# The mask term of the attention scores on two 64-row array tiles with the transposed mask as weights

## The chip, the cores and the metric

The kernel runs on the 8 cores of one Trainium2 chip, each core with its own eighth of the output. A core has five engines that work side by side, each through its own list of instructions in order: PE (TensorE, matrix products; its weight loads, PEld, are listed apart), DVE (VectorE), ACT (ScalarE), POOL (GpSimd) and SP (SyncE, which here only issues DMAs). They meet at semaphores. The metric is the device time in microseconds of the slowest core, as the median of several executions. Lower is better.

## What is computed

A gated cross-attention block over 128 sequences of 64 tokens of width 128, followed by a product-key expert layer. The change lies in the attention, whose reference is:

```python
Q = (query @ W_q.T).reshape(b, q_len, 16, 8).transpose(0, 2, 1, 3)
K = (keys @ W_k.T).reshape(b, k_len, 16, 8).transpose(0, 2, 1, 3)
V = (values @ W_v.T).reshape(b, k_len, 16, 8).transpose(0, 2, 1, 3)
scores = jnp.einsum('bhqd,bhkd->bhqk', Q, K) * scale
dist = (query_pos[:, :, None] - key_pos[:, None, :]).astype(scores.dtype)
scores = scores - _slopes(16)[None, :, None, None] * dist[:, None, :, :]
scores = jnp.where(mask[:, None, :, :] == 0, -jnp.inf, scores)
m = jnp.max(scores, axis=-1, keepdims=True)
e = jnp.exp(scores - m)
attn = e / (1.0 + jnp.sum(e, axis=-1, keepdims=True))
out = jnp.einsum('bhqk,bhkd->bhqd', attn, V)
```

The query is the layer-normed `x`, keys and values are `ctx_1024`. After it `x + tanh(g_xattn) * out @ W_o.T` is normed over the whole batch, and the expert layer (top 8 of 32 by 32 product keys per head, then gathered experts) follows.

## The kernel before

Every core runs the attention over the whole batch (the norm needs statistics of all of it) and the expert layer for its own 16 sequences. The attention goes in 64 steps. A step `i` is one pair of sequences: 128 partitions are (sequence of the pair, query), and the scores of 16 heads by 64 keys are 1024 columns, in two PSUM banks of 512, 3 and 4. Bank 3 holds heads 0 to 7, bank 4 heads 8 to 15. Four steps make a group; there are 16 groups, and the projections of Q, K and V, the casts, the layer norm and the loads go by group, two or three groups ahead.

All orders are written out by hand: each engine has a `step(k)`, and what an engine does in step k is fixed.

- PE, `step` (L965): `scores(k)`, `values(k-2)`, `attn_wo(k-4)`, `probs_T(k-1)`, `attn_turn(k-3)`, and then one of four group tasks: `project_q` (L861), `project_k` (L869), `project_v` (L878), or the transposes `z_turn` (L889) and `x_turn` (L856).
- DVE, `step` (L1206): maximum over the keys (L1210), two subtractions of it (L1187, one a bank, which release the bank by the semaphore `shifted`), the residual of step k-4 (L1203), the division for step k-2 (L1193 to L1198), and statistics (L1102, L1108, L1144).
- ACT, `step` (L737): a group task (`q_high`, `k_high`, `v_out` L708 with `c_high` L681 and L682, or `x_out`), then the copy of the transposed probabilities of step k-1 (L760), the exponentials of step k (L765) and `attn_out(k-3)` (L721).
- POOL by group (L561): the layer norm's variance and root, normalising, `q_low` (L521), `k_low` (L525), `mask_term(g+1)` (L531) and `c_low(g+3)` (L529).
- SP by group (L422): the context load, the Q and K operands, writes of Q and K to DRAM and back, and every second group a piece of the mask (L342) and of x (L338).

The mask comes in as int32, one row a query: eight pieces of 8 steps, each 128 partitions by 8 by 64, and all of it stays in `maskI`. `mask_term(g)` turns four steps of it into bf16, 0 or -1e30, in `mb` (two buffers). `scores(i)` (L892) then opens each bank with a matmul (L900) whose weights are the 128 by 128 identity `idb` and whose moving operand is `mb[:, t]`, repeated for the 8 heads: 512 columns. It uses all 128 rows of the array, once for bank 3 and once for bank 4. The 16 products of Q and K follow (L906). They use 64 rows each, rows 0 to 63 for the heads of bank 3 and rows 64 to 127 for those of bank 4, in turn. `values` (L928) uses 128 rows and 64 columns of the array.

Of the kernel before, what the change touches and what calls it, by code (L numbers as in the profile page):

```python
# [6 lines left out]
BF16 = mybir.dt.bfloat16  # L7
F16 = mybir.dt.float16
I32 = mybir.dt.int32
U16 = mybir.dt.uint16  # L10
ALU = mybir.AluOpType
# [3 lines left out]
P = 128  # L15
B, S, D = 128, 64, 128
T = B * S // P
# [6 lines left out]
HG = H // NR  # L24
QK_DMAS = 2 * (3 + 3) + 1
XPIECE = 8
FH, NK, K8 = 8, 32, 8
HI, LO = 128, 8
PACK = 4
G4 = 4  # L30
# [16 lines left out]
MASKED = -1.0e30  # L47
# [12 lines left out]
def slope_constants():  # L60

    rest = np.asarray(SLOPES, np.float32) * np.float32(SCORE / POS_SCALE)
    rows = np.zeros((NR, HD, HG), np.float32)
    for part in range(3):
        top = rest.astype(np.float16).astype(np.float32)
        rest = rest - top
        rows[:, 2 * part] = rows[:, 2 * part + 1] = top.reshape(NR, HG)
    return rows.reshape(NR * HD, HG)


def wait(eng, sem, value):

    if value > 0:
        eng.wait_ge(sem, value)
# [30 lines left out]
    return ap.unsqueeze(len(s)).broadcast_to(s + [count])  # L105


def gated_block(nc, x, ctx_T, kpos, mask, g_x, g_f, wq_T, wk_T, wv_T, wo_T, gamma, beta, w_ffn, keys_T,
                key_in_T, key_out, slope_rows, out):
    x_t = x.rearrange("(i c) s d -> (c s) i d", c=2)  # L110
    mask_t = mask.rearrange("(i c) q k -> (c q) i k", c=2)
    out_t = out.rearrange("(i c) s d -> (c s) i d", c=2)


# [5 lines left out]
    with es:  # L120
        def sb(name, shape, dt=F32):
            return es.enter_context(nc.sbuf_tensor(name, shape, dt))[:]

        def sem(name):
            return es.enter_context(nc.semaphore(name))
# [5 lines left out]
        idb = sb("idb", [P, P], BF16)  # L131
# [24 lines left out]
        def carver(area, total, start=0):  # L156
            at = [start]

            def carve(shape, dt=F32):
                n = int(np.prod(shape[1:]))  # L160
                words = n if dt in (F32, I32) else (n + 1) // 2
                v = area[0:shape[0], at[0]:at[0] + words]
                at[0] += (words + 7) // 8 * 8
                assert at[0] <= total, at[0]
                if dt != F32:
                    v = v.bitcast(dt)
                if len(shape) > 2:
                    names = "abcde"[:len(shape) - 1]
                    v = v.rearrange(f"p ({' '.join(names)}) -> p {' '.join(names)}",
                                    **{c: shape[1 + q] for q, c in enumerate(names)})  # L170
                return v
            return carve, at
# [4 lines left out]
        carve, _ = carver(AR, WORDS)  # L177
# [1 line left out]
        WkT = carve([P, D])  # L179
        WvT = carve([P, D])  # L180
        WoT = carve([P, D])
        maskI = carve([P, T, S], I32)
        cT = [carve([P, GT]) for _ in range(2)]
        xnb = [carve([P, G4, D]) for _ in range(2)]
        znb = [carve([P, G4, D]) for _ in range(2)]
        mb = [carve([P, G4, S], BF16) for _ in range(2)]
        xT = carve([P, GT])
        QHL = carve([P, 2, GT], F16)
        KHL = carve([P, 2, GT], F16)
# [20 lines left out]
        zcarve, _ = carver(A32, P * HALF, 2 * FH * D)  # L210
# [11 lines left out]
        carve, at = carver(AR, WORDS)  # L222
# [26 lines left out]
        PS = es.enter_context(nc.psum_tensor("PS", [P, 8, 512], F32))[:]  # L249

        in_pos, in_slope, in_wk, in_w, in_g, in_f, in_e = (
            sem(n) for n in ("in_pos", "in_slope", "in_wk", "in_w", "in_g", "in_f", "in_e"))
        in_m = [sem(f"in_m{n}") for n in range(T // XPIECE)]
        in_x = [sem(f"in_x{n}") for n in range(T // XPIECE)]
        ids, zeros, slopes_in, w_scaled = sem("ids"), sem("zeros"), sem("slopes_in"), sem("w_scaled")
# [11 lines left out]
        mask_ok, scores_ok, max_ok, shifted, probs = (sem(n) for n in ("mask_ok", "scores_ok", "max_ok", "shifted", "probs"))  # L267
# [68 lines left out]
        def _(sp):  # L336
            def load_x(n):
                sp.dma_start(X[:, XPIECE * n:XPIECE * n + XPIECE, :],  # L338
                             x_t[:, XPIECE * n:XPIECE * n + XPIECE, :]).then_inc(in_x[n], 16)

            def load_mask(n):
                sp.dma_start(maskI[:, XPIECE * n:XPIECE * n + XPIECE, :],  # L342
                             mask_t[:, XPIECE * n:XPIECE * n + XPIECE, :]).then_inc(in_m[n], 16)

            def load_ctx(g):
                wait(sp, c_sb, g - 1)
# [54 lines left out]
            sp.dma_start(bn[:, 0:1], gamma.unsqueeze(1)).then_inc(in_g, 16)  # L401
            sp.dma_start(bn[:, 1:2], beta.unsqueeze(1)).then_inc(in_g, 16)
            load_mask(0)
            sp.wait_ge(pos_ok, 1)
            for part in range(2):
# [16 lines left out]
            for g in range(NG):  # L422
                if g + 3 < NG:
                    load_ctx(g + 3)
                if g + 1 < NG:
                    k_operands(g + 1)
                    q_operands(g + 1)
                if g + 2 < NG:
                    q_to_dram(g + 2)
                    k_to_dram(g + 2)  # L430
                if g % 2 == 0 and g // 2 + 1 < T // XPIECE:
                    load_mask(g // 2 + 1)
                    if g // 2 + 3 < T // XPIECE:
                        load_x(g // 2 + 3)
                if g == NG - 2:
                    sp.dma_start(wfn, w_ffn.rearrange("(m p) d -> p m d", p=P)).then_inc(in_f, 16)
                    sp.dma_start(keyT, keys_T).then_inc(in_f, 16)
                    sp.dma_start(kinT, key_in_T).then_inc(in_e, 16)
                    sp.dma_start(kout, key_out.rearrange("(p l) d -> p l d", l=LO)).then_inc(in_e, 16)
# [11 lines left out]
        def _(pool):  # L451
# [79 lines left out]
            def mask_term(g):  # L531
                wait(pool, in_m[G4 * g // XPIECE], 16)
                wait(pool, scores_ok, G4 * (g - 1))
                pool.tensor_scalar(mb[g % 2], maskI[:, G4 * g:G4 * g + G4, :], 0.0, MASKED, ALU.is_equal,
                                   ALU.mult).then_inc(mask_ok, 1)

            pool.wait_ge(ids, 7)
# [5 lines left out]
            for v in Vall:  # L543
                for h2 in range(2):
                    pool.memset(v[64 * h2:64 * h2 + 64, :, h2, HD:HD + 1], 1.0).then_inc(zeros, 1)
            pool.wait_ge(zeros, 2 + 3 * VBUFS)
            mask_term(0)
            ln_variance(1)
            ln_root(1)
# [297 lines left out]
        def _(pe):  # L847
# [44 lines left out]
            def scores(i):  # L892
                g, t = divmod(i, G4)
                par = g % 2
                if t == 0:
                    pe.wait_ge(qk_in[par], 16 * QK_DMAS * (g // 2 + 1))
                    pe.wait_ge(mask_ok, g + 1)
                for n in range(NR):
                    wait(pe, shifted, 2 * (i - 1) + n + 1)
                    pe.matmul(PS[:, 3 + n, :].rearrange("p (h k) -> p h k", k=S), idb,  # L900
                              mb[par][:, t].unsqueeze(1).broadcast_to([P, HG, S]), start=True, stop=False, skip_group_check=True)

                for h in range(HG):
                    for n in range(NR):
                        r = slice(64 * n, 64 * n + 64)
                        last = pe.matmul(PS[:, 3 + n, S * h:S * h + S], Qp[par][r, h].rearrange("p c s t -> p (c s) t")[:, :, t], Kp[par][r, h, t],  # L906
                                         start=False, stop=(h == HG - 1), skip_group_check=True)
                last.then_inc(scores_ok, 1)
# [502 lines left out]
def own_first(a, core):  # L1411
    return np.concatenate([a[OWN_B * core:], a[:OWN_B * core]])


def laid_out(inputs, core):

    x, ctx, kpos, mask = (own_first(inputs[n], core) for n in BY_BATCH)
    by_head = lambda w: w.reshape(NR, HG, HD, D).transpose(3, 1, 0, 2).reshape(D, H * HD)
    return {
        "x": x,  # L1420

        "ctx_T": ctx.reshape(NG, G4, 2, S, D).transpose(0, 4, 2, 3, 1).reshape(NG, D, GT),
        "kpos": kpos.reshape(T, 2, S).transpose(1, 0, 2).reshape(B, S),
        "mask": mask,
        "g_xattn": inputs["g_xattn"],
        "g_ffn": inputs["g_ffn"],
        "wq_T": by_head(inputs["L0_xattn_W_q"]),
        "wk_T": by_head(inputs["L0_xattn_W_k"]),
        "wv_T": inputs["L0_xattn_W_v"].T,
        "wo_T": inputs["L0_xattn_W_o"].T,  # L1430
        "gamma": inputs["L0_ffn_gamma"],
        "beta": inputs["L0_ffn_beta"],
        "w_ffn": inputs["L0_ffn_w_q"],
        "keys_T": inputs["L0_ffn_keys"].transpose(3, 2, 0, 1),
        "key_in_T": inputs["L0_ffn_key_in"].reshape(HI, LO, D).transpose(2, 1, 0),
        "key_out": inputs["L0_ffn_key_out"],
        "slope_rows": slope_constants(),
    }
# [14 lines left out]
```

## Time and profile before

| | us |
|---|---|
| median of 3 runs | 447.43 |
| the three runs | 446.29, 447.43, 448.96 |
| the profiled execution | 446.03 |
| its span on the slowest core (core 7) | 443.9 |
| spans of the 8 cores | 436.6 to 443.9 |
| PE, PEld busy | 359.7 (81%), 288.6 (65%) |
| DVE, ACT, POOL busy | 379.3 (85%), 263.5 (59%), 225.7 (51%) |
| first scores, last subtraction of a maximum | 34.73, 294.3 |

A profile is one execution. Busy time is the time in which an engine has an instruction under way. The chain of waits follows the work that ended last back through whatever released it. The timeline lists instructions in order of time, merged where equal ones follow each other; "[0.40 <-PE PS L906]" behind one is the idle time of its engine before it, and what ended that. A matmul's listed length includes its way through the array, so how fast matmuls follow each other is read from their starts.

### The profile page before, as it was taken

The page shows a single profiled execution, that of the slowest core. Times are in us where ns is not written, and L with a number is a line of the kernel's source. Part 1 is how long each engine was busy: PE and PEld are TensorE (multiplying, and loading weights), DVE is VectorE, ACT ScalarE, POOL GpSimd, SP SyncE. Part 2 cuts the span into 40 slices and gives each one's busy share as a digit, 9 for nine tenths or more (in the row PEclk, how much of TensorE's full clock was granted, in tenths as well). Part 3 has the DMA queues.
Part 4 walks back from the last instruction along what each step waited for, and adds up shares of the span by engine and source line. Part 5 has one row for each costly group of instructions (what it writes and reads, how often), then busy time and mean ns, then how long its engine had stood idle before and what let it go on. Part 6 is the DMA issues. An engine that isn't in the chain of part 4 may idle for free.

```text
span 443.9 us, 15057 instructions; the slowest of 8 cores (436.6 to 443.9 us)
## 1 busy us (share of the span) xinstructions
PE 359.7 (81%) x5684; PEld 288.6 (65%) x5684; DVE 379.3 (85%) x1305; ACT 263.5 (59%) x561; POOL 225.7 (51%) x495
## 2 busy tenths in 40 slices
PE   0448999999999999999999998988695131749885
PEld 0224877887887787787788787778472031639885
DVE  5455888999999999999999899983499999999972
ACT  2154888989888888988988986560474111311110
POOL 5831657677688768768768734425113654100000
PEclk9995999999999999999999999996599555657669
DMA  6648643634643643644533424400000000000000
GB/s 159 128 102 187 194 129 93 172 121 107 158 120 86 180 128 102 158 128 101 140 105 95 124 81 124 154 3 1 1 1 1 1 1 1 1 4 3 13 15 25
DMA packets 61655, 38.24 MB, mean 86 GB/s; under 512 B 15632, under 2 KB 54544, under 8 KB 61584
## 3 DMA queue, kind: packets, MB, share of 16 engines
q1 hardware_dynamic: 61584, 37.28, 31.5%
q8 instruction: 46, 0.75, 0.7%
q14 instruction: 25, 0.20, 0.2%
HBM read 27.82 MB, written 9.18 MB: 83 GB/s over the span
## 4 chain that ended last, share of the span: by engine, by line
PE 39%; DVE 26%; ACT 17%; issue 11%; DMA 3%; POOL 2%; SPq 1%; ACTq 0%; DVEq 0%; POOLq 0%
PE PS L916 8%; PE PS L928 7%; ACT AR L765 5%; DVE A L1267 5%; PE PS L940 5%; ACT AR L708 4%; DVE AR L1337 4%; ACT AR L760 4%; PE PS L861 3%; PE PS L900 3%; PE PS L906 3%; DVE AR L1324 2%; PE PS L1075 2%; PE PS L869 2%; DVE AR L1187 2%
## 5 line engine op out<-in xcount | busy, mean ns | idle before, releaser
L760 ACT ACTIVATE AR<-PS 128x512 f32<-128x512 f32 x128 | 69.8, 596 | 42.8 <-PE PS L916 42.1
L1210 DVE TENSOR_REDUCE AR<-PS 128x16 f32<-128x1024 f32 x64 | 77.8, 1216 | 12.9 <-PE PS L906 12.8
L1187 DVE TENSOR_TENSOR AR<-PS,AR 128x512 f32<-128x512 f32 x128 | 82.5, 686 | 2.2
L928 PE MATMUL PS<-AR 128*64 128x18 f32 x2048 | 71.5, 212 | 6.1 <-DVE attn L1198 2.2
L765 ACT ACTIVATE AR<-AR 128x512 f32<-128x512 f32 x128 | 73.7, 632 | 0.0
L928 PEld LDWEIGHTS PS<-AR 128*64 128x64 f32 x2048 | 65.3, 138 | 10.3 <-ACT AR L760 6.2
L916 PE MATMUL PS<-idf,AR 128*128 128x128 f32 x512 | 67.4, 275 | 0.0
L916 PEld LDWEIGHTS PS<-idf,AR 128*128 128x128 f32 x512 | 58.6, 142 | 0.1
L508 POOL TENSOR_SCALAR AR<-X,ln_mean,ln_rstd 128x128 f32<-128x128 f32 x114 | 49.9, 449 | 1.7
L900 PE MATMUL PS<-AR,idb 128*128 128x512 bf16 x128 | 39.2, 387 | 3.7 <-DMA AR<-q_d 3.5
L906 PEld LDWEIGHTS PS<-AR 64*128 64x128 f16 x1024 | 22.2, 115 | 26.8 <-issue 26.8
L1267 DVE TENSOR_TENSOR A<-AR,iota 128x4096 f16<-128x4096 f16 x16 | 36.9, 2312 | 0.0
L838 ACT ACTIVATE AR<-PS 128x512 f16<-128x512 f32 x16 | 9.4, 596 | 41.2 <-PE PS L1056 41.2
L940 PE MATMUL PS<-AR 128*128 128x128 f32 x128 | 31.5, 328 | 2.3 <-DVE X L1203 0.7
L529 POOL TENSOR_TENSOR A<-AR,A 128x512 f16<-128x512 f32 x13 | 15.2, 1166 | 29.5 <-ACT AR L682 29.5
L906 PE MATMUL PS<-AR 64*128 64x64 f16 x1024 | 29.2, 198 | 0.0
L491 POOL TENSOR_TENSOR ln_pow<-ln_var,minus_half 128x8 f32<-128x8 f32 (+1 forms) x19 | 27.9, 1468 | 1.5
L1056 PEld LDWEIGHTS PS<-AR,A 64*128 64x128 f16 x1024 | 18.6, 114 | 14.4 <-DVE A L1267 12.4
L1025 PE MATMUL PS<-idh,planes 128*128 128x128 f16 x80 | 8.3, 299 | 24.2 <-POOL planes L635 13.3
L1056 PE MATMUL PS<-AR,A 64*128 64x16 f16 x1024 | 19.8, 176 | 9.9 <-DVE AR L1376 8.8
L869 PE MATMUL PS<-A 128*128 128x512 f16 x48 | 14.3, 411 | 14.7 <-DVE A L1159 11.7
L525 POOL TENSOR_TENSOR AR<-AR 128x512 f16<-128x512 f32 x14 | 16.4, 1168 | 18.5 <-ACT AR L688 18.3
(132 smaller groups left out, 755.6 us busy)
## 6 DMA issues: line engine op xcount, KB each, us to landing
AR<-k_d SPq DMA_DIRECT2D x96, 64.0 KB, 2.8
AR<-q_d SPq DMA_DIRECT2D x96, 64.0 KB, 3.2
X<-in_x SPq DMA_DIRECT2D x8, 512.0 KB, 6.7
AR<-in_ctx_T SPq DMA_DIRECT2D x16, 256.0 KB, 5.0
k_d<-AR SPq DMA_DIRECT2D x16, 256.0 KB, 2.2
q_d<-AR SPq DMA_DIRECT2D x16, 256.0 KB, 2.2
AR<-in_mask SPq DMA_DIRECT2D x8, 256.0 KB, 3.6
AR<-kpos_d SPq DMA_DIRECT2D x16, 128.0 KB, 3.4
```

Source lines behind the costliest of these rows:

```text
L508: pool.tensor_scalar(dst[:, t, :], X[:, G4 * g + t, :], ln_mean[:, n % 2, i:i + 1], ln_rstd[:, n % 2, i:i + 1], ALU.add, ALU.mult).then_in ...
L760: act.activation(e_sb[:, 512 * n:512 * n + 512], PS[:, 5 + n, :], ACT.Copy).then_inc(e_T_sb, 1)
L765: act.activation(e[:, 512 * n:512 * n + 512], e[:, 512 * n:512 * n + 512], ACT.Exp, scale=1.0 / SCORE).then_inc(probs, 1)
L900: pe.matmul(PS[:, 3 + n, :].rearrange("p (h k) -> p h k", k=S), idb, mb[par][:, t].unsqueeze(1).broadcast_to([P, HG, S]), start=True, stop ...
L906: last = pe.matmul(PS[:, 3 + n, S * h:S * h + S], Qp[par][r, h].rearrange("p c s t -> p (c s) t")[:, :, t], Kp[par][r, h, t], start=False, ...
L916: last = pe.transpose(PS[:, 5 + n, c * P:c * P + P], E[i % 2][:, 2 * p:2 * p + 2, :].rearrange("p h k -> p (h k)"), idf)
L928: last = pe.matmul(PS[64 * c:64 * c + 64, 7, 18 * p:18 * p + 18], ET[i % 2][:, p, 64 * c:64 * c + 64], Vt[g % VBUFS][:, t, c, p], start=Tr ...
L940: pe.matmul(wo_place(i), aT, WoT, start=True, stop=True).then_inc(wo_ok, 1)
L1056: last = pe.matmul(PS[:, 2 * (n % RING) + a, 2 * LO * t:2 * LO * t + 2 * LO], A[r, n % A_SLOTS, u, :, k], Bm[p % 2].rearrange("p u c l k - ...
L1187: dve.tensor_tensor(E[i % 2][:, hs, :], PS[:, 3 + n, :].rearrange("p (h k) -> p h k", k=S), rows(smax[:, hs], S), ALU.subtract).then_inc(s ...
L1210: dve.tensor_reduce(smax, PS[:, 3:5, :].rearrange("p b (h k) -> p (b h) k", k=S), AX.X, ALU.max).then_inc(max_ok, 1)
L1267: dve.tensor_tensor(A[:, n % A_SLOTS], of_unit(hi16[:, p], gi).unsqueeze(2).broadcast_to(shape), iota.unsqueeze(1).broadcast_to(shape), AL ...
```

## The change

The weights and the moving operand of the mask matmul change places, and 64 rows are used in place of 128. The mask is laid out transposed by the host: a partition is a key, and a row holds the 128 (sequence, query) columns; the 64 keys stand twice, on partitions 0 to 63 and on 64 to 127. For bank 3 the weights are rows 0 to 63 of it (64 by 128) and the moving operand is the 64 by 64 corner of the identity, repeated for the 8 heads; for bank 4 the same on rows 64 to 127. The two matmuls still write 512 columns each.

The mask so laid out is twice as large: a piece is 128 partitions by 8 by 128. Three pieces are held in turn instead of all eight, so a load waits until `mask_term` has read the piece whose place it takes. `mask_term` converts 512 columns a group where it converted 256.

```diff
+MASK_SLOTS = 3
-        maskI = carve([P, T, S], I32)
+        maskI = carve([P, MASK_SLOTS, XPIECE, P], I32)
-        mb = [carve([P, G4, S], BF16) for _ in range(2)]
+        mb = [carve([P, G4, P], BF16) for _ in range(2)]
             def load_mask(n):
-                sp.dma_start(maskI[:, XPIECE * n:XPIECE * n + XPIECE, :],
-                             mask_t[:, XPIECE * n:XPIECE * n + XPIECE, :]).then_inc(in_m[n], 16)
+                wait(sp, mask_ok, XPIECE // G4 * (n - MASK_SLOTS + 1))
+                sp.dma_start(maskI[:, n % MASK_SLOTS], mask_T[:, XPIECE * n:XPIECE * n + XPIECE, :]).then_inc(in_m[n], 16)
             def mask_term(g):
                 wait(pool, in_m[G4 * g // XPIECE], 16)
                 wait(pool, scores_ok, G4 * (g - 1))
-                pool.tensor_scalar(mb[g % 2], maskI[:, G4 * g:G4 * g + G4, :], 0.0, MASKED, ALU.is_equal,
+                n, at = divmod(G4 * g, XPIECE)
+                pool.tensor_scalar(mb[g % 2], maskI[:, n % MASK_SLOTS, at:at + G4], 0.0, MASKED, ALU.is_equal,
                                    ALU.mult).then_inc(mask_ok, 1)
                 for n in range(NR):
+                    r = slice(64 * n, 64 * n + 64)
                     wait(pe, shifted, 2 * (i - 1) + n + 1)
-                    pe.matmul(PS[:, 3 + n, :].rearrange("p (h k) -> p h k", k=S), idb,
-                              mb[par][:, t].unsqueeze(1).broadcast_to([P, HG, S]), start=True, stop=False, skip_group_check=True)
+                    pe.matmul(PS[:, 3 + n, :].rearrange("p (h k) -> p h k", k=S), mb[par][r, t],
+                              idb[r, r].unsqueeze(1).broadcast_to([64, HG, S]), start=True, stop=False, skip_group_check=True)
-        "mask": mask,
+        "mask_T": np.tile(mask.reshape(T, 2, S, S).transpose(3, 0, 1, 2).reshape(S, T, P), (2, 1, 1)),
```

## Rows read from the trace of the kernel before

**Rows 1.** Windows: busy time of each engine in three of twelve equal periods.

```profile
core 7: us, PE busy (x) PEld busy (x) DVE busy (x) ACT busy (x) POOL busy (x), PEclk, DMA share, GB/s
52.58:68.96 16.38, 15.79 (x265) 12.73 (x265) 14.84 (x37) 14.21 (x32) 9.42 (x21) 1.00 0.46 125
...
118.26:134.67 16.41, 16.24 (x269) 13.18 (x269) 15.58 (x38) 14.25 (x33) 13.94 (x26) 1.00 0.46 116
...
233.00:249.44 16.44, 16.29 (x269) 13.20 (x269) 14.94 (x34) 14.23 (x33) 11.79 (x25) 1.00 0.42 108
```

**Rows 2.** Chain of waits in one such period: start, length, what.

```profile
158.56 0.43 PE PS L900 x2
...
161.36 0.66 ACT AR L760 x2
...
168.70 0.49 PE PS L940 x2
```

**Rows 3.** Timeline of DVE: the first maximum of all, and three of one group.

```profile
36.40 1.22 DVE L1210 TENSOR_REDUCE AR<-PS 128x16 f32<-128x1024 f32 x1 [2.66 <-PE PS L906]
...
167.61 1.21 DVE L1210 TENSOR_REDUCE AR<-PS 128x16 f32<-128x1024 f32 x1
...
171.89 1.23 DVE L1210 TENSOR_REDUCE AR<-PS 128x16 f32<-128x1024 f32 x1 [0.40 <-PE PS L906]
...
184.00 1.21 DVE L1210 TENSOR_REDUCE AR<-PS 128x16 f32<-128x1024 f32 x1
```

**Rows 4.** Timeline around one pair of mask matmuls, weight loads (PEld) among them.

```profile
158.18 0.31 PEld L900 LDWEIGHTS PS<-AR,idb 128*128 128x128 bf16 x2
158.39 0.59 PE L900 MATMUL PS<-AR,idb 128*128 128x512 bf16 x2
158.91 0.34 PEld L906 LDWEIGHTS PS<-AR 64*128 64x128 f16 x16 [0.42 <-issue]
158.92 0.45 PE L906 MATMUL PS<-AR 64*128 64x64 f16 x16
159.30 1.11 PE L928 MATMUL PS<-AR 128*64 128x18 f32 x32
```

**Rows 5.** Step 1, at half clock: two lines of PE's timeline, one of the chain.

```profile
40.95 0.62 PE L906 MATMUL PS<-AR 64*128 64x64 f16 x16
41.50 1.97 PE L916 MATMUL PS<-idf,AR 128*128 128x128 f32 x8
...
40.16 0.85 PE PS L900 x2
```

**Rows 6.** Groups by line: weights of the mask matmul, and the maximum.

```profile
L900 PEld LDWEIGHTS PS<-AR,idb 128*128 128x128 bf16 x128 | 12.0, 99 | 18.1 <-issue 10.8 <-DVE AR L1187 3.7
L1210 DVE TENSOR_REDUCE AR<-PS 128x16 f32<-128x1024 f32 x64 | 77.8, 1216 | 12.9 <-PE PS L906 12.8
```

**Rows 7.** Timeline of POOL: the conversion of one group and what follows it.

```profile
179.31 1.10 POOL L534 TENSOR_SCALAR AR<-AR 128x256 bf16<-128x256 int32 x1
182.80 1.17 POOL L529 TENSOR_TENSOR A<-AR,A 128x512 f16<-128x512 f32 x1 [2.39 <-ACT AR L682]
```

**Rows 8.** The start: DMA issues with landing times, a wait of SP, one of POOL.

```profile
X<-in_x SPq DMA_DIRECT2D x8, 512.0 KB, 6.7
...
AR<-in_mask SPq DMA_DIRECT2D x8, 256.0 KB, 3.6
...
SPq L352 <- DVE AR L1132: 3.1, 1, 3.1
...
27.37 0.21 POOL L474 TENSOR_TENSOR ln_mean<-ln_in 128x8 f32<-128x8 f32 x1 [4.86 <-DVE ln_in L1102]
```

**Rows 9.** Chain of waits where the attention ends, 260 to 285 us.

```profile
260.86 0.43 PE PS L900 x2
...
261.73 1.24 DVE AR L1210
...
284.38 0.43 PE PS L900 x2
```

More of the change, by code:

```diff
@@ L105, in rows, with gated_block @@
     return ap.unsqueeze(len(s)).broadcast_to(s + [count])
-def gated_block(nc, x, ctx_T, kpos, mask, g_x, g_f, wq_T, wk_T, wv_T, wo_T, gamma, beta, w_ffn, keys_T,
+def gated_block(nc, x, ctx_T, kpos, mask_T, g_x, g_f, wq_T, wk_T, wv_T, wo_T, gamma, beta, w_ffn, keys_T,
                 key_in_T, key_out, slope_rows, out):
     x_t = x.rearrange("(i c) s d -> (c s) i d", c=2)
-    mask_t = mask.rearrange("(i c) q k -> (c q) i k", c=2)
     out_t = out.rearrange("(i c) s d -> (c s) i d", c=2)
```

## Prediction

> **What bounds the kernel now.** I read the page first. PE is busy 81% of the span and DVE 85%, so the average names no bound, and I went on to windows. The chain of waits repeats itself from 52.58 us to 249.44 us in twelve periods of about 16.4 us, one for each group of four steps. In a period PE is busy 16.2 to 16.3 us (15.8 in the first), DVE some 15 to 15.6, ACT 14.2, POOL 9 to 14, all at a granted clock of 1.00, the 2.4 GHz level [rows 1]. So PE has next to no free time there, but DVE and ACT are close behind. What PE gives up is a gain only up to the next bound.
>
> The chain of one period says where PE's time counts [rows 2]. From 161.36 to 168.70 us it lies on ACT, which in that step has the V copies and two context casts besides its usual work. Then PE follows again; the other 9.05 of 16.39 us are nearly all PE's. Of the four pairs of mask matmuls of a period, two (one of them at 158.56) lie on the PE part. The other two run while ACT is late, and are worth nothing.
>
> The timeline of DVE gives the second bound. From the maximum at 167.61 to the same one of the next group at 184.00 are 16.39 us, and in them DVE waits once, 0.40 us, for scores [rows 3]. Everything else follows without a gap, so DVE alone needs 15.99 us a period. That is a ceiling: whatever PE saves, a period can't lose more than 0.40 us.
>
> **The pair of mask matmuls.** Now: the first starts at 158.39 and the first score product at 158.92, so a pair costs 0.53 us [rows 4]. The chain gives 0.43 for the two streams of 512 columns, 0.215 each [rows 2]. The other 0.10 is the change from 128-row to 64-row matmuls: the weights of the pair were loaded while PE was still on the work ahead (from 158.18), but the first weights of the scores start at 158.91, after both streams [rows 4].
>
> After: the pair is itself made of 64-row matmuls. The change of array shape moves ahead of the pair, and the scores then follow in the same shape. There are as many such changes as before, one into 64 rows and one out of them. So the 0.10 stays, now ahead of the pair.
>
> Do two 64-row matmuls on different rows run side by side? No matmul of 512 columns shows it, but the scores do, since they alternate between the two halves. At full clock 64 columns take 0.215 x 64/512 = 0.027 us, so 16 in a row would take 0.43; they start at 158.92 and `values` at 159.30, so they took 0.38 [rows 4]. In step 1 PE is at half clock (512 columns take 0.85/2 = 0.425, 64 take 0.053): 16 in a row would take 0.85, and they took 0.55, from 40.95 to 41.50 [rows 5]. They overlap, and what is left at full clock, 0.024 a piece, is the spacing of their starts. I take that for the lag of the second tile. New pair: 0.10 + 0.215 + 0.024 = 0.34, a saving of 0.19. At half clock it is 0.425 less a lag of 0.034 (0.55/16), 0.39.
>
> From both sides: full overlap is the best end, 0.19. The other end is no overlap and the second weights not hidden, 0.10 + 0.215 + 0.10 + 0.215 = 0.63 (the load is 0.099 [rows 6]), a loss of 0.10. I take the near end, because the scores in step 1 are the same two halves in the same alternation.
>
> The Trainium skill ("TensorE: Matmul & The Clock Gate", Part 3) states 3.07 times for four row tiles of 512 columns, 77% of the ideal. The pair's two streams would by that take 0.43/1.54 = 0.28 us and save 0.15, an estimate that would put the result 1.4 us above mine; no row here shows tiles of that length.
>
> **How many count.** Of the 64 pairs 32 lie on the chain: three in the first group, two of them at half clock (one is at 40.16 [rows 5]); two in each of twelve periods; three from 249.44 to 261.73, where DVE takes the chain over (the last is at 260.86); and two after that (the last at 284.38) [rows 9]. Elsewhere to the end of the attention DVE holds the chain, and there is nothing to win. Sum: 30 x 0.19 + 2 x 0.39 = 6.5 us. In a period it is 0.38 of the 0.40 that DVE leaves; the two limits nearly meet. The ceiling over the whole attention: DVE waits 12.8 us for scores [rows 6], 2.66 of it for the very first ones [rows 3], of which the half-clock pair can give back 0.4; so at most 10.5 us.
>
> **The rest of the change**, all costed at nothing, with its cover:
> - The conversion doubles: 256 columns take 1.10 us [rows 7], 512 then about 2.2 in proportion. After it POOL waits 2.39 us for ACT before `c_low` [rows 7], and the 1.1 us go into that wait. In the fullest period POOL is busy 13.94 of 16.41 us [rows 1], which leaves 2.5. Without the cover up to 1.1 us a group would move on to the layer norm and the Q and K parts behind it. The masks are ready for the next group long before they are used.
> - At the start the first piece of the mask lands later: 256 KB took 3.6 us, 512 KB of x 6.7 [rows 8], so between 0 and 3.1 us. Behind it in SP's queue are the positions, the first K write and the K operands. They have 3.1 us to spare, since SP then waits that long for Q [rows 8]. The first conversion on POOL ends 1.1 us later, ahead of a 4.86 us wait [rows 8].
> - Later pieces share the DMA engines, busy under half of the time [rows 1]. They are used a group or more after they are asked for.
> - The new wait of SP's `load_mask` has the load of x, the context and the operands of the next group queued behind it. It asks for a conversion that POOL has done some three groups earlier: piece n is loaded in group 2n-2 and needs groups up to 2n-5 converted. It never holds.
>
> **The sum.** From the profiled execution: 446.03 - 6.5 = 439.5. That run is 1.4 us under the median of the three shown (447.43), whose spread is 2.7. The forecast for the median is 447.43 - 6.5 = 440.9.
>
> **The rivals.**
> - A, the weights of the first scores are not hidden, because they go to rows that a mask tile is still using: one more gap like that of 0.10 between pair and scores, so a pair saves 0.09 and a slow one some 0.2. 30 x 0.09 + 2 x 0.2 = 3.1: 444.3. Against it: the two weight loads of the pair end at 158.49, on the same 128 rows that its first matmul has been using since 158.39 [rows 4]. Chance 0.12, half of it on each side of 0.5%. The Trainium skill states this as a rule ("TensorE: Matmul & The Clock Gate", Part 3, "The mechanism": a weight load overlaps running matmuls only where its row group differs); by it the result would be this 444.3.
> - B, the two tiles run one after the other, with their weights hidden. A pair costs 0.53 as now: 447.4. For it: no row shows two 512-column tiles side by side. Against it: step 1. Chance 0.10.
> - C, slower: the tiles run one after the other, and each also waits for its own weights. A pair costs 0.63, PE's part of a period grows by 0.2, and nothing else gives way, as PE has no free time there. 30 x 0.10 + 2 x 0.2 = 3.4: 450.8. It decides from where a pair costs over 0.53. For it: 0.10 at the change of shape is seen now. Against it: within one shape the scores' loads cost nothing visible. Chance 0.07.
> - D, the full ceiling: the two late pairs of a period count as well because the shift of PE also frees ACT, and DVE runs without a wait from end to end. 447.43 - 10.5 = 436.9. Against it: ACT's part of the period, 7.3 us, is work and doesn't shrink. Chance 0.06.
> - That the change doesn't do what it says (tiles on the same rows, or in one bank) I can rule out from the code: slices 0 to 63 and 64 to 127 are taken of both operands, and the banks are 3 and 4.
>
> **How the numbers follow.** Forecast 0.65, A 0.12, B 0.10, C 0.07, D 0.06. Half a per cent, 2.2 us, is about what a measurement of this kernel can tell from no change. Faster: 0.65 + 0.06 + 0.06 = 0.77. Same: 0.06 + 0.10 = 0.16. Slower: 0.07. The range reaches from just above D to B, 437.5 to 447.0: it holds the forecast with a smaller saving per pair (at 0.12 it is 443.2) and A.
>
> **What would show it.** In the profile after, the two starts of L900 lie about 0.02 us apart, not 0.21, and the first score follows the second mask matmul's start by about 0.22 (by A 0.32; by B and C the starts are 0.2 or 0.3 apart). A period is 16.0 us, DVE's wait at the maximum is nearly gone from it, and the maximum of DVE stands on the chain in more places. POOL's wait ahead of `c_low` shrinks by about 1 us. The prediction is wrong if the period stays at 16.4 with the tiles overlapped: then the cycle through ACT takes more from the saving than I read from the chain.

## The result and the profile after

The changed kernel took 445.35 us (median of 20 runs, 441.56 to 447.97), the kernel before 448.09 us in the same session (20 runs). The ratio is 0.9946, with an interval of 0.9926 to 0.9966: faster by about half a per cent, or 2.4 us (0.0054 x 448.09). The forecast was 6.5 us. The sign was right, the size was not. Some executions of either kernel fall into a slower state, in which the cores of a die show a lower granted clock; ratios and mean spans below leave those out.

The profiled execution shows how differently its cores fared. The spans of the eight cores:

```profile
core: us from the first to the last instruction, mean granted TensorE clock
core 0: 441.8 us, clock 0.862
...
core 4: 433.5 us, clock 0.906
```

Core 4 is the one to read first, since nothing disturbs it; I set it against core 4 of the kernel before, or against core 7 where [rows] are named; its periods are the same within 0.02 us. The new pair, timeline of PE and its weight loads (PEld):

```profile
149.06 0.10 PEld L902 LDWEIGHTS PS<-idb,AR 64*128 64x128 bf16 x2 [0.76 <-issue]
149.06 0.39 PE L902 MATMUL PS<-idb,AR 64*128 64x512 bf16 x2
149.08 0.53 PEld L908 LDWEIGHTS PS<-AR 64*128 64x128 f16 x16
149.29 0.43 PE L908 MATMUL PS<-AR 64*128 64x64 f16 x16
149.65 1.11 PE L930 MATMUL PS<-AR 128*64 128x18 f32 x32
```

The first score starts 0.23 us after the first mask matmul; before, it was 0.53 [rows 4]. The two 64-row tiles run side by side, as forecast. The idle time of PEld now stands ahead of the pair, where the array changes from 128 to 64 rows, and the scores' weights start loading at 149.08, while the mask tile on the same rows still streams. Rival A's rule in the Trainium skill ("TensorE: Matmul & The Clock Gate", Part 3, "The mechanism": a weight load overlaps only where the row group differs) asked for a gap here, and the trace shows none.

The period, from DVE's timeline of core 4:

```profile
149.76 1.23 DVE L1212 TENSOR_REDUCE AR<-PS 128x16 f32<-128x1024 f32 x1 [0.24 <-PE PS L908]
...
165.86 1.22 DVE L1212 TENSOR_REDUCE AR<-PS 128x16 f32<-128x1024 f32 x1 [0.23 <-PE PS L908]
```

A group takes 16.10 us, where it took 16.39 [rows 3]; I had forecast 16.0. DVE's wait at the maximum is 0.24, not gone. Busy times from the first maximum to the last, first in the kernel before, then in the changed one (columns as in [rows 1]):

```profile
37.07:292.26 255.19, 248.92 (x4106) 200.32 (x4106) 238.23 (x552) 213.69 (x464) 169.94 (x347) 0.99 0.47 127
```

```profile
33.11:283.96 250.85, 236.68 (x4106) 197.65 (x4106) 237.10 (x552) 213.54 (x464) 182.82 (x347) 1.00 0.51 138
```

PE's busy time falls by 12.2 us and the stretch by 4.34. So PE now waits where it was busy. By line, ahead of `values` (last entries: its idle time and who ended it), before and after:

```profile
L928 PE MATMUL PS<-AR 128*64 128x18 f32 x2048 | 71.3, 212 | 5.2 <-DVE attn L1198 2.5 <-ACT AR L760 1.8
```

```profile
L930 PE MATMUL PS<-AR 128*64 128x18 f32 x2048 | 71.3, 212 | 13.3 <-ACT AR L761 7.2 <-DVE attn L1200 4.2
```

PE's idle time there grows from 5.2 to 13.3 us, and that is where most of the saving went. Most of what is listed is waiting for ACT (7.2 us, before 1.8). In an undisturbed period it stands in the step in which ACT is late (0.42 us ahead of the `values` at 161.70), beside the path, and costs nothing there. The wait that costs is a short one for DVE: `values` writes into the place that DVE's division of the output before has to read first. One period's chain of waits shows its price:

```profile
152.81 0.32 PE PS L902 x2
153.13 0.26 PE PS L908 x16
153.39 0.12 issue
153.52 1.11 PE PS L930 x32
...
155.58 0.58 ACT AR L761
...
162.90 0.49 PE PS L942 x2
```

The chain calls the 0.12 ahead of `values` issue. What ended it is read from DVE's timeline: the division of that step and, in the kernel before, that of the step of [rows 4]:

```profile
152.97 0.29 DVE L1200 TENSOR_TENSOR attn<-PS,AR 128x128 f32<-128x128 f32 x1
```

```profile
158.72 0.29 DVE L1198 TENSOR_TENSOR attn<-PS,AR 128x128 f32<-128x128 f32 x1
```

After, the division ends at 153.26 and `values` starts 0.26 us behind it, at 153.52. The same 0.26 stands in every undisturbed period, and it is nowhere shorter. Before, the division ended at 159.01 and `values` started at 159.30 [rows 4], 0.29 behind it. So in the kernel before PE came only 0.03 to 0.04 us later than the division would have let it: that was the slack.

From ACT's copy of the transposed probabilities at 155.58 to PE at 162.90 are 7.32 us; before, the same part was 7.34, from 161.36 to 168.70 [rows 2]. ACT's part hasn't shrunk, and both pairs on the PE part did: 0.32 + 0.26 each, against 0.43 for the pair [rows 2] and 0.38 for the scores behind it [rows 4]. That is 0.23 a pair, 0.46 a period. But `values` of the second pair now can't follow at once: 0.12 of idle time, and 1.11 for `values` where the gapless one of the first pair has 1.04. 0.46 less 0.19 is 0.27, which is the gain per period within the hundredths of these rows. The division hangs on the maximum of the first pair's scores and so comes only 0.23 earlier; of the second pair's 0.23 the slack alone counts (0.23 + 0.04 = 0.27).

### The profile page after: what moved, and what is told of

The parts are those of the page before. It is cut to its first block, busy times and chain, and to the rows that moved or that the text cites. A ratio compares the mean times of both kernels' runs of the same rounds, so it can differ in the third digit from the quotient of the medians.

```text
span 441.9 us, 15057 instructions; the slowest of 8 cores (433.5 to 441.9 us)
## 1 busy us (share of the span) xinstructions
PE 350.3 (79%) x5684; PEld 287.4 (65%) x5684; DVE 378.6 (86%) x1305; ACT 262.9 (59%) x561; POOL 239.3 (54%) x495
## 4 chain that ended last, share of the span: by engine, by line
PE 38%; DVE 30%; ACT 17%; issue 10%; POOL 2%; DMA 2%; SPq 0%; ACTq 0%; DVEq 0%; POOLq 0%
PE PS L918 8%; PE PS L930 8%; ACT AR L766 5%; DVE A L1269 5%; PE PS L942 4%; PE PS L862 4%; DVE AR L1339 4%; ACT AR L709 4%; ACT AR L761 4%; DVE AR L1189 3%; DVE AR L1212 3%; PE PS L902 2%; PE PS L870 2%; DVE AR L1326 2%; PE PS L1077 2%
## 5 line engine op out<-in xcount | busy, mean ns | idle before, releaser
L930 PEld LDWEIGHTS PS<-AR 128*64 128x64 f32 x2048 | 66.7, 139 | 18.9 <-ACT AR L761 11.3
L918 PE MATMUL PS<-idf,AR 128*128 128x128 f32 x512 | 68.4, 278 | 0.7 <-issue 0.7
L918 PEld LDWEIGHTS PS<-idf,AR 128*128 128x128 f32 x512 | 59.6, 144 | 1.0 <-issue 0.8
L908 PEld LDWEIGHTS PS<-AR 64*128 64x128 f16 x1024 | 27.9, 113 | 6.9 <-issue 0.5
L535 POOL TENSOR_SCALAR AR<-AR 128x512 bf16<-128x512 int32 x16 | 31.2, 1953 | 1.4
L902 PE MATMUL PS<-idb,AR 64*128 64x512 bf16 x128 | 26.9, 398 | 1.7 <-DMA AR<-q_d 1.3
L1027 PE MATMUL PS<-idh,planes 128*128 128x128 f16 x80 | 8.1, 295 | 24.4 <-POOL planes L636 13.3
```

The lines of the kernel that those rows point to most:

```text
L918: last = pe.transpose(PS[:, 5 + n, c * P:c * P + P], E[i % 2][:, 2 * p:2 * p + 2, :].rearrange("p h k -> p (h k)"), idf)
L930: last = pe.matmul(PS[64 * c:64 * c + 64, 7, 18 * p:18 * p + 18], ET[i % 2][:, p, 64 * c:64 * c + 64], Vt[g % VBUFS][:, t, c, p], start=Tr ...
```

## The experiments

**The changed kernel once more**, as the base for the runs below.

> The changed kernel once more, for a second profile of all cores. Theory (PE, ahead of ACT's late step, now stands still for 1 us and more in the first groups, and the granted clock then falls to the 1.2 GHz level for 3.4 us): some cores again have one such stretch between 45 and 100 us, with 1.2 to 1.7 us more in that group, and the others are undisturbed with periods of 16.11. Rival (the stretches of the first profile were chance, as were those at 0.81): no core shows one.

Measured: 444.88 us, the kernel before 447.55; ratio 0.9948 [0.9916, 0.998]. The mean span over all cores is 439.2 us, against 441.8 before: 2.6 us. Two cores again have one stretch at half clock, from 50.6 and 55.0 us on, and each loses 1.7 us in that group; 0.81 shows in none.

**Which part of the change does it?** First the old matmuls with the new traffic: the doubled loads and conversion stay, and PE reads only half of each converted row.

```diff
+                 mb[par][:, t, 0:S].unsqueeze(1).broadcast_to([P, HG, S]),   # as before, half of the row
+        "mask": np.tile(mask.reshape(T, 2, S, S).transpose(1, 2, 0, 3).reshape(P, T, S), (1, 1, 2)),
```

> The kernel before with the mask loads and the conversion of the changed one: 512 KB a piece in three places, 512 columns converted a group, of which PE's old matmul (128 rows, identity as weights) uses the first half. Theory (the shortfall lies in PE's loops, and the larger mask is covered): the period stays at 16.38 and the time within 0.3% of before. Rival (the larger loads delay PE, through its instruction loads or the operands): PE shows standstills of 1 to 2 us in the middle of a line as the changed kernel does on cores 0, 2 and 5, and the time is 1 to 3 us over before.

Measured: 448.94 against 447.12; ratio 1.0019 [0.9989, 1.0049], period 16.38. POOL's conversion and its wait ahead of `c_low` (last entry), by line:

```profile
L535 POOL TENSOR_SCALAR AR<-AR 128x512 bf16<-128x512 int32 x16 | 31.2, 1953 | 1.4
...
L529 POOL TENSOR_TENSOR A<-AR,A 128x512 f16<-128x512 f32 x13 | 15.1, 1163 | 18.5 <-ACT AR L683 18.5
```

The same wait was 29.8 us in the kernel before (core 4). The conversion grew to 1.95 us, and the wait took it in. The cover holds; on the whole run the doubled traffic costs between nothing and 0.5%. Two cores have a standstill of PE inside a line, 1.9 and 1.5 us, as the rival asked, and one core of the kernel before has one of 1.05. So this run bounds what the traffic costs and doesn't put it at nothing.

Then the operands swapped without the tiling: mask as weights on 128 rows, the identity's first 64 columns as the moving operand.

```diff
-                              mb[par][r, t], idb[r, r].unsqueeze(1).broadcast_to([64, HG, S])
+                              mb[par][:, t], idb[:, 0:S].unsqueeze(1).broadcast_to([P, HG, S])
```

> The changed kernel with the operands changed over but all 128 rows used: the weights are all 128 rows of the transposed mask, the moving operand the first 64 columns of the identity, whose lower half is zero. No 64-row tiles, so the two mask matmuls can't overlap; loads, conversion and layout as changed. Theory (the gain of a pair is the overlap of two 64-row tiles): the starts of a pair 0.21 us apart, period 16.38 as before, time within 0.3% of before. Rival (what the operands are counts as well): a period between 16.1 and 16.3.

Measured: 447.66 against 447.79; ratio 1.0016 [0.9984, 1.0048]. The timeline of PE in core 4:

```profile
153.84 0.59 PE L901 MATMUL PS<-idb,AR 128*128 128x512 bf16 x2
154.36 0.45 PE L907 MATMUL PS<-AR 64*128 64x64 f16 x16
```

The pair takes 0.52, as before, and a period is 16.38 (maxima at 150.58 and 166.96). Without the two tiles side by side nothing of the gain is left.

**Does the mask's traffic cost anything in the changed kernel?** Only the first piece is loaded and only the first two groups are converted; the other 7 loads and 14 conversions are left out.

```diff
-                    load_mask(g // 2 + 1)
-                if g + 1 < NG:
+                if g == 0:
                     mask_term(g + 1)
-                    pe.wait_ge(mask_ok, g + 1)
+                    pe.wait_ge(mask_ok, min(g + 1, 2))
```

> The changed kernel with only the first piece of the mask loaded and only the first two groups converted; the later groups reuse those two. Left out: seven of eight mask loads and fourteen of sixteen conversions. Theory (cover holds): period 16.11 as in the changed kernel, time within 0.3% of it. Rival (the larger loads and conversions cost what is missing): no standstills of PE, every core near the 251 us that the undisturbed cores need from the first to the last maximum, and 1.5 to 2.5 us less than the changed kernel.

Measured: 443.21 against 447.12; ratio 0.992 [0.9885, 0.9955], period 16.11, mean core 438.7 us. The period is that of the changed kernel, so the traffic costs it nothing. The time doesn't decide: it lies 0.3% under the changed kernel's, which fits the theory and the rival, and the intervals overlap. The run shows something else. In five of its eight cores PE falls to half clock for a while in the second or third group. Core 1, timeline of PE:

```profile
64.16 1.11 PE L929 MATMUL PS<-AR 128*64 128x18 f32 x32 [0.87 <-ACT AR L760]
...
65.69 1.64 PE L917 MATMUL PS<-idf,AR 128*128 128x128 f32 x8
...
67.34 1.91 PE L861 MATMUL PS<-AR 128*128 128x512 f32 x2
```

and the windows there (PE, PEld, DVE, ACT and POOL busy, granted clock, DMA share, GB/s):

```profile
62.60:66.00 3.40, 2.44 (x57) 2.09 (x56) 3.30 (x8) 3.17 (x7) 2.57 (x9) 0.99 0.32 88
66.00:69.40 3.40, 3.40 (x12) 1.81 (x12) 1.42 (x7) 2.51 (x6) 2.96 (x7) 0.50 0.42 96
```

PE stood waiting for ACT ahead of `values`, and then the granted clock was 0.50, the 1.2 GHz level; the eight transposes took 1.64 us instead of 1.04, and the two products behind them 1.91 instead of 1.02. Stretches at 0.50 that begin between 45 and 280 us show in 10 of 24 cores with the changed matmuls (this run and the two of the changed kernel), and in one of 40 with the old matmuls (the kernel before, the two runs above and the two below), there after a standstill of 2.0 us. Of the 24 cores nearly all have a wait of about 0.8 us for ACT in each of the second and third groups; eight of the ten stretches begin 1 to 2 us behind such a wait, the other two behind longer standstills (1.8 and 2.4 us), and the remaining cores kept their clock. A group with such a stretch takes 1.6 to 1.7 us longer. Before, PE's idle time for ACT ahead of `values` was 1.8 us in the whole run of core 4; after, it is 7.2.

**Is it really the loop through DVE's division that eats the second pair?** Then making the division later must lengthen the period by what it is delayed, less the slack. In DVE's step the two statistics go ahead of it.

```diff
-                if 2 <= k < T + 2:
+                if T <= k < T + 2:
                     attended(k - 2)
 ...                                          # residual, x2_stats, x_stats
+                if 2 <= k < T:
+                    attended(k - 2)
```

> The changed kernel with DVE's statistics of a step (two or three instructions, 0.4 to 0.6 us) ahead of the attention division instead of behind it; DVE's work is the same. Theory (after the change `values` waits for the division of the step before, and this wait is in the loop that sets the period): the wait ahead of `values` grows by 0.4 us and the period from 16.11 to about 16.5, 5 us over the attention. Rival (DVE's total or ACT alone sets the period): the period stays at 16.11.

Measured: 451.77 against 447.55; ratio 1.0066 [1.0028, 1.0105], period 16.62. DVE's work is the same; only its order differs. The chain of one period in core 4:

```profile
154.79 0.32 PE PS L902 x2
...
155.42 1.24 DVE AR L1212
...
158.26 0.29 DVE ln_in L1110
...
159.15 0.30 DVE attn L1200
...
159.69 1.11 PE PS L930 x32
```

Of the two pairs only the first is left on the chain: it leads to DVE's maximum, subtraction, statistics and division, and for that division PE's `values` waits, behind the second pair. The division now starts 3.73 us after the maximum (155.42 to 159.15), where it was 3.21 (149.76 to 152.97): 0.52 later. The period is 0.51 longer. The whole delay counts, so in the changed kernel this loop was already what set the period. `values` starts 0.25 behind the division's end, as above. The opposite test, the wait taken away, has no measurement.

**What sets the period besides?** ACT's late step holds 7.3 of the 16 us. In it `c_high` (the cast of the next context) can be issued a step later, ahead of `x_out`; on the changed kernel and on the kernel before.

```diff
-                    if s == 2 and g + 3 < NG:
-                        c_high(g + 3)
 ...                                          # the branch of s == 3
+                        c_high(g + 3)
```

> The changed kernel with ACT's two context casts (`c_high`) one step later, in the step that has the fewest group tasks, so that ACT is no longer late by them in the step of the V copies. Theory (a period after the change is a loop through ACT's late step and DVE, in which PE's saving counts once, and the waits for ACT also drop the clock): PE no longer waits for ACT ahead of `values`, the period falls to what DVE needs alone, 15.99 to 16.0, no stretch at 1.2 GHz within the attention, and the time is 1.5 to 3 us under the changed kernel, 0.988 of before. Rival (the period is held by DVE and PE alone): period 16.1, time as the changed kernel's.

> The kernel before with the same move of ACT's context casts. Theory: PE alone needs 16.39 less its two waits for ACT of 0.19 each, about 16.0 a period, and DVE alone 15.99, so the period falls to 16.0 to 16.1: the move alone is worth as much as the changed mask term, 0.990 of before. Rival (PE is the bound and its waits for ACT aren't in the loop): period 16.39, time as before.

Measured: 443.33 (ratio 0.9883 [0.9834, 0.9933]) on the changed kernel and 445.35 (0.9979 [0.9934, 1.0023]) on the kernel before, both against 447.55. The period falls to 15.77 and to 16.09. The theory of the first had 15.99 to 16.0 and no stretch at 1.2 GHz, and missed both; that its time of 0.988 came true is luck, as the two errors offset each other. For the second 0.990 was forecast; its time can't be told from that of the kernel before, though its mean core gains 2.9 us (438.9 against 441.8). Two groups of the changed kernel (115 to 150 us in core 4) take 17.5 us each. Core 4, POOL and PE:

```profile
117.36 2.23 POOL L560 MEMSET planes<- 128x2560 f16 x1
...
129.95 1.95 POOL L535 TENSOR_SCALAR AR<-AR 128x512 bf16<-128x512 int32 x1
...
132.01 0.39 PE L901 MATMUL PS<-idb,AR 64*128 64x512 bf16 x2 [1.36 <-issue]
...
134.47 1.92 PE L917 MATMUL PS<-idf,AR 128*128 128x128 f32 x8
```

POOL clears the first half of the selection planes from 117.36 on, has no pause after that, and converts the next mask only by 131.90; PE stands still 1.36 us and starts the pair right behind it. Here the doubled conversion has lost its cover; with the old conversion the same move leaves one group of 17.0 us. The transposes then took 1.92 us instead of 1.04; all eight cores have a stretch at half clock between 131 and 141 us. So the same move once more with the planes cleared in the last two groups.

```diff
-                if g in (3 + TABLE_PIECES, 4 + TABLE_PIECES):
+                if g in (NG - 2, NG - 1):
```

> The changed kernel with ACT's context casts one step later and with POOL's two clearings of the selection planes moved from groups 4 and 5 to the last two, where POOL has time. Theory (with the casts later, POOL's 2.2 us in groups 4 and 5 made PE wait for normalised x, which with the fall of the clock took 1.7 us in each of two groups): groups 5 and 6 fall from 17.5 to 15.8 us, and the time by 3 us to 0.981 of before. Rival (the long groups have another cause): they stay at 17.5.

> The kernel before with the same two moves (casts one step later, planes cleared late). Theory (PE alone holds this kernel then): period 16.09, the group of 17.0 falls to 16.1, 0.993 of before; the change of the mask term, beside the same moves, is then worth 0.32 us a period and some 5 us in all, twice what it is worth by itself. Rival (what the moves give, the change gives too): both kernels within 0.3% of each other.

Measured, both against 447.79: 440.09 on the changed kernel (ratio 0.9841 [0.9794, 0.9888]), the fastest of all, and 443.86 on the kernel before (0.9904 [0.9868, 0.9941]). The periods are 15.77 and 16.09, and the two groups of 17.5 are gone. Mean cores: 433.7 and 437.7 us, 4.1 apart. In the slowest core, the time, the two differ by 0.0063, 2.8 us, where some 5 were forecast; with intervals of 0.004 to 0.005 either way that isn't told from the 2.4 us of the change by itself. The chain of the kernel before with both moves lies on PE alone, with all four pairs of a period on it:

```profile
148.85 0.43 PE PS L899 x2
...
152.76 0.43 PE PS L899 x2
...
156.69 0.43 PE PS L899 x2
...
160.82 0.43 PE PS L899 x2
```

Under it the changed matmuls could have given 4 x 0.23 = 0.92 a period. They gave 0.32, because DVE's own work then sets it. Core 4 of the fastest kernel, DVE's timeline:

```profile
149.73 1.21 DVE L1211 TENSOR_REDUCE AR<-PS 128x16 f32<-128x1024 f32 x1
...
165.49 1.21 DVE L1211 TENSOR_REDUCE AR<-PS 128x16 f32<-128x1024 f32 x1
```

From 149.73 to 165.49 no instruction of DVE shows a wait, 15.76 us. That is DVE's need; I had read 15.99 from the kernel before.

**Do the half-clock stretches matter for the time?** PE gets something to do while it waits: the pair is issued three times in the first step of each group, into the same place with `start`, so the result is that of the last.

```diff
+                for again in range(3 if t == 0 and i > 0 else 1):
                     for n in range(NR):
```

> The changed kernel with the pair of mask matmuls issued three times over in the first step of each group (the last one counts), 0.43 us of work for PE where it otherwise waits for ACT. Theory (PE's wait of about 1 us in the first groups is what lets the granted clock fall to the 1.2 GHz level for 3.4 us): no such stretch between 45 and 280 us except behind a standstill for instructions, period 16.11, mean over the cores 0.3 to 0.8 us under the changed kernel's in spite of more work. Rival (the fall has another cause): 2 to 5 of the 8 cores show one in groups 0 to 3, as in the changed kernel.

Measured: 445.74 against 447.79; ratio 0.9957 [0.992, 0.9993]. Core 2, timeline of PE:

```profile
63.64 0.82 PE L904 MATMUL PS<-idb,AR 64*128 64x512 bf16 x6
64.29 0.43 PE L910 MATMUL PS<-AR 64*128 64x64 f16 x16
65.15 1.11 PE L932 MATMUL PS<-AR 128*64 128x18 f32 x32 [0.43 <-ACT AR L761]
```

Three pairs take 0.65, 0.22 each, and the period stays 16.11, so the two extra pairs lie in a wait. From 50 us on no core has a half-clock stretch in the attention; core 4 has one in its first group, from 42.7 to 49.5. The mean core is 438.5 us, 0.7 less than the changed kernel's 439.2, which is little more than the scatter of such means (0.3 to 0.4); the slowest core, which is the time, shows no gain (0.9957 against 0.9948). Ten stretches of 1.65 us in 24 cores come to the same 0.7, as an estimate. So these stretches cost the mean core some 0.7 us, and don't explain the rest. The run with the division later agrees on their cause: before 260 us only its core 0 has standstills of such a length, and none of its cores has a stretch between 55 and 275 us; the two that follow, at 275.7 and 276.9, come behind waits of 0.9 us for DVE.

## Why the prediction was right in sign and wrong in size

**The pair: right, a little better than forecast.** Forecast 0.53 to 0.34 with the change of shape counted, 0.24 from the first mask matmul to the first score; measured 0.23, and on the chain a pair saves 0.23 rather than 0.19. The change of array shape did move ahead of the pair. The tiles overlap with a lag of at most 0.01 (0.22 for a pair back to back, against 0.215 for one stream), not 0.024; the estimate of 0.28 from the 3.07 times that the Trainium skill ("TensorE: Matmul & The Clock Gate", Part 3) states for four row tiles was too slow for these two.

**How many count: the step that failed.** "Two in each of twelve periods" took both pairs of the PE part as worth their full price. `values` can start only when DVE has divided the last output out of its bank, and that division stands in DVE's order behind the maximum and the subtraction of the scores issued one pair earlier. In the kernel before, PE came to `values` 0.03 to 0.04 us later than that allowed, so the wait isn't on the chain. With PE 0.23 earlier per pair it is, and each period gives back 0.19 of 0.46. In short, the second pair of a period is worth little, because the loop from the first one through DVE ends at the same `values`. From first to last maximum, core 4:

| stretch | forecast | measured |
|---|---|---|
| first group | -0.58 (2 pairs) | 15.61 to 14.91, -0.70 |
| twelve periods | -4.56 (24 pairs) | 197.40 to 194.05, -3.35 |
| from there to the last maximum | -0.95 (5 pairs) | 42.18 to 41.89, -0.29 |
| sum | -6.09 | 255.19 to 250.85, -4.34 |

The outer ends are those of the windows above; the rows at the inner borders, before and then after:

```profile
52.68 1.23 DVE L1210 TENSOR_REDUCE AR<-PS 128x16 f32<-128x1024 f32 x1 [0.18 <-PE PS L906]
...
250.08 1.21 DVE L1210 TENSOR_REDUCE AR<-PS 128x16 f32<-128x1024 f32 x1
```

```profile
48.02 1.23 DVE L1212 TENSOR_REDUCE AR<-PS 128x16 f32<-128x1024 f32 x1
...
242.07 1.21 DVE L1212 TENSOR_REDUCE AR<-PS 128x16 f32<-128x1024 f32 x1
```

Of the last 0.29, 0.28 falls in the first group of that stretch; the two pairs forecast behind 261.73 gave nothing that shows. The forecast 0.39 of the pair ahead of the first maximum can't be seen: that maximum comes anywhere from 32.6 to 36.0 us in the cores of one execution.

**From 4.3 to 2.6 us: not in the forecast at all.** An undisturbed core gains 4.34, the mean core 2.6. What I had costed at nothing was that PE, no longer the tightest engine, waits at new places. The half-clock stretches account for some 0.7 of it. From the first maximum to the last, 24 profiled cores at the old period (the kernel before and the two runs at 16.38) take 255.8 us on the mean, the 16 of the changed kernel 252.5. So within the attention 3.3 of the 4.3 are left; in that loss lie the half-clock stretches, the 0.81 of two cores shown below, and single standstills of PE of 1 to 2 us inside a line, which both kernels have. The other 0.7 lies outside this stretch or in the scatter of the means. Its cause stays open, and the doubled traffic isn't ruled out for a part of it.

**The ceiling: mis-sized.** "DVE alone needs 15.99" added up a timeline that shows waits only from some size on. It is 15.76; the room below 16.39 was 0.63, not 0.40. This moved no term of the sum.

**The rest: right.** The doubled conversion (1.95, forecast 2.2) went into POOL's wait; loads and SP's new wait cost nothing that shows in the period. Rivals A, B and C are ruled out by the 0.23, D by the period of 16.1. The sentence under which the prediction would be wrong named the right family, a cycle through another engine, but the wrong engine: ACT's part stayed at 7.3, and DVE's division took the saving.

## What to carry to other kernels

A saving on a chain that runs through an engine's in-order work counts in full only until another of that engine's waits comes last: for each instruction behind the saved one, look up how late its other waits arrived, not only the one that the chain names. Where other engines need nearly the whole period too (here DVE 15.76 of 16.39 us), try the change together with the moves that free the others; the same edit was worth 2.6 us on the mean core by itself and 4.1 (437.7 to 433.7) with two moves that freed ACT and POOL, though in the time of the slowest core the two gains, 2.4 and 2.8 us, can't be told apart.

## What was unexpected of the hardware

- Behind a single standstill of 0.8 to 0.9 us in an otherwise busy stretch, PE went on at the 1.2 GHz level in some cores and not in others (the rows of the run with one mask load).
- Two neighbouring cores of one die show a third level together, for a while. The changed kernel, windows of cores 1 and 2:

```profile
core 1: us, PE busy (x) PEld busy (x) DVE busy (x) ACT busy (x) POOL busy (x), PEclk, DMA share, GB/s
107.00:125.00 18.00, 17.33 (x306) 14.81 (x304) 17.32 (x40) 15.50 (x35) 14.54 (x26) 1.00 0.67 170
...
core 2: us, PE busy (x) PEld busy (x) DVE busy (x) ACT busy (x) POOL busy (x), PEclk, DMA share, GB/s
107.00:125.00 18.00, 18.00 (x273) 14.86 (x270) 16.12 (x40) 14.61 (x33) 13.33 (x25) 0.81 0.69 161
```

  PE of core 2 is busy all the time at 0.81 and gets through 273 matmuls where core 1 does 306. The Trainium skill ("TensorE: Matmul & The Clock Gate", Part 1) states a limit of 13/16, which is 0.81, for the whole die; here cores 0 and 1 of the same die stay at 1.00. Within the attention it was seen in this one execution, and it is no part of the explanation above except for the loss of cores 2 and 3. Behind the attention, from 314 us on, three of the twelve profiled executions show it, each time on such a pair of cores together: in the run with the casts later on cores 4 and 5 alone, in the one with the pair issued three times on cores 6 and 7 alone, here on 0 and 1, 4 and 5, and 6 and 7.
- The weights of 64-row tiles load while another tile streams on the same rows: the scores' first load starts 0.02 us after the mask pair does, and the first score 0.23 after it.
